# Softplus stretch of a two-direction state-space block: decays three tiles ahead, other items in the stretch, gates and half of the first norm moved into it

### What does this kernel compute?

```python
h = layernorm(x) * (1 + ca) + sa
# _mamba, once forwards and once on the flipped sequence:
xh, z = split(h @ in_proj.T)            # 256 channels each
xc = silu(conv4(xh) + conv_b)
dt, Bm, Cm = split(xc @ x_proj.T)       # 64, 16, 16
delta = softplus(dt @ dt_w.T + dt_b)
state[t] = state[t-1] * exp(delta[t] * A) + (delta[t] * xc[t]) * Bm[t]   # 256 x 16 states
y = sum_s(state * Cm) + xc * Dsk
y = (y * silu(z)) @ out_proj.T
a = layernorm(h + yf + yb) * ln_w + ln_b
x = x + ga * a                          # ga, gb: clamped gates from c @ wmod
h = layernorm(x) * (1 + cb) + sb
x = x + gb * expert_choice_ffn(h)       # 8 experts, the 64 best tokens each, by softmax(h @ Wg)
```

### What does the change do?

The softplus moves to the tile in which the last DT item ends (tile 19, 19 and 23 of the first three units, from `schedule()`). There ScalarE makes the decays of the next two tiles before it and a third after it, and none in the two tiles that follow. The items are put in another order: two tiles of the stretch hold no item (first and third unit) or the two O items (second unit), and in the third unit two Z items go ahead of X and two to the end. The gates go from tile 9 to the tile after the softplus; the two additions of `g0` go from tiles 11 and 13 to tiles 8 and 10 of the second unit. Stages 5 and 6 of the first sequence's norm (statistics of the second layer norm) go to tiles 24 and 25, the others are respaced, and these stages and the additions now stand between the tile's two scans, ahead of the item. For that sequence GpSimd adds epsilon itself, ahead of its power.

```diff
-NORM_AT = {8: 0, 9: 1, 11: 2, 12: 3, 13: 4, 14: 5, 15: 6, 30: 7}
-POW_AT = (9, 15)
+NORM_AT = {9: 0, 10: 1, 12: 2, 14: 3, 16: 4, 24: 5, 25: 6, 30: 7}
+POW_AT = (10, 25)
...
         if u + 1 < NU:
-            items += [("X", 0, u + 1)]
-            items += [(k, j, u - 1) for k, j in LAST_ITEMS] if u > 0 else [("Z", j, u) for j in range(4)]
-            items += [("X", j, u + 1) for j in range(1, 4)]
-            items += [("B", 0, u + 1), ("B", 1, u + 1), ("BT", 0, u + 1)]
-            items += [("DT", j, u + 1) for j in range(4)] + [("Z", j, u + 1) for j in range(4)]
-            items += [("DU", j, u + 1) for j in range(4)]
+            turned = [(k, j, u - 1) for k, j in LAST_ITEMS[0:4]]
+            added = [(k, j, u - 1) for k, j in LAST_ITEMS[4:6]]
+            early = [("X", 0, u + 1)]
+            z = [("Z", j, u + 1) for j in range(4)]
+            x = [("X", j, u + 1) for j in range(1, 4)]
+            steps = [("B", 0, u + 1), ("B", 1, u + 1), ("BT", 0, u + 1)] + [("DT", j, u + 1) for j in range(4)]
+            turns = [("DU", j, u + 1) for j in range(4)]
+            if u == 0:
+                items = early + [("Z", j, 0) for j in range(4)] + x + steps + [None, None] + z + turns
+            elif u + 2 < NU:
+                items = early + turned + x + steps + added + z + turns
+            else:
+                items = early + turned + added + z[0:2] + x + steps + [None, None] + turns + z[2:4]
...
+            if it[0] == "DT":
+                softplus_at[u] = at - NH * DS * u + 1
...
-SP_AT = 22
-GATES_AT, ADD_LN_AT = 9, (11, 13)
+PARTS, ENDS, SP_AT = schedule()
+GATES_AT, ADD_LN_AT = SP_AT[0] + 1, (NH * DS + 8, NH * DS + 10)
...
+                if b == 0:      # rstd_pow, GpSimd
+                    g_.tensor_scalar(rstd[:, rs], mv[:, rs, 1], EPS, None, ALU.add).then_inc(eps_added, 1)
+                    g_.wait_ge(eps_added, pows[0])
...
+                since = t - SP_AT[u] if u + 1 < NU else -1      # ScalarE, every tile
-                elif e + 1 < NT:
+                elif e + 1 < NT and since not in (1, 2):
                     exp_tile(e + 1)
+                if since == 0:
+                    exp_tile(e + 2)
...
-                if e % (DS * NH) == SP_AT and g // DS + 1 < NU:
-                    softplus(g // DS + 1)
+                if since == 0:
+                    softplus(u + 1)
+                    exp_tile(e + 3)
...
                     for n in rows:                               # norm_stage 1 and 6
                         last = nc.vector.bn_aggr(mv[:, n, :], st[:, n, :])
-                    step(last)
-                    nc.vector.tensor_scalar(rstd[:, rs], mv[:, rs, 1], EPS, None, ALU.add).then_inc(var_ready, 1)
+                    if b == 0:
+                        last.then_inc(var_ready, 1)
+                    else:
+                        step(last)
+                        nc.vector.tensor_scalar(rstd[:, rs], mv[:, rs, 1], EPS, None, ALU.add).then_inc(var_ready, 1)
...
                 scan_chunk(e, 0)                                 # VectorE, every tile
...
+                if e in ADD_LN_AT:
+                    add_ln_b(ADD_LN_AT.index(e))
+                if e - NH * DS * (NU - 2) in NORM_AT:
+                    norm_stage(0, NORM_AT[e - NH * DS * (NU - 2)])
                 if e and ENDS[e - 1] is not None:
                     item_v(*ENDS[e - 1])
                 scan_chunk(e, 1)
                 if e == GATES_AT:
                     gates()
-                if e in ADD_LN_AT:
-                    add_ln_b(ADD_LN_AT.index(e))
-                if e - NH * DS * (NU - 2) in NORM_AT:
-                    norm_stage(0, NORM_AT[e - NH * DS * (NU - 2)])
```

More of the change, by code:

```diff
@@ L65, in schedule @@
 def schedule():
-    parts = [[] for _ in range(NT)]
+    parts, softplus_at = [[] for _ in range(NT)], [0] * (NU - 1)
     for u in range(NU):
@@ L70, in schedule @@
         if u + 1 < NU:
-            items += [("X", 0, u + 1)]
-            items += [(k, j, u - 1) for k, j in LAST_ITEMS] if u > 0 else [("Z", j, u) for j in range(4)]
-            items += [("X", j, u + 1) for j in range(1, 4)]
-            items += [("B", 0, u + 1), ("B", 1, u + 1), ("BT", 0, u + 1)]
-            items += [("DT", j, u + 1) for j in range(4)] + [("Z", j, u + 1) for j in range(4)]
-            items += [("DU", j, u + 1) for j in range(4)]
+            turned = [(k, j, u - 1) for k, j in LAST_ITEMS[0:4]]
[11 more added lines that the diff above has]
+                items = early + turned + added + z[0:2] + x + steps + [None, None] + turns + z[2:4]
         at = NH * DS * u
         for it in items:
+            if it is None:
+                at += 1
+                continue
+            if it[0] == "DT":
+                softplus_at[u] = at - NH * DS * u + 1
             for p in range(0, parts_of(it[0]), 2):
@@ L81, in schedule @@
                 at += 1
-        assert at <= NH * DS * (u + 1) - 2
+        assert at <= NH * DS * (u + 1) - 1
     at = NH * DS * (NU - 1)
@@ L90, in schedule @@
     ends = [[it for it, p in row if p == parts_of(it[0]) - 1] for row in parts]
-    return parts, [row[0] if row else None for row in ends]
-PARTS, ENDS = schedule()
-SP_AT = 22
+    return parts, [row[0] if row else None for row in ends], softplus_at
+PARTS, ENDS, SP_AT = schedule()
 DIRECT = [DS * u + s for u, s in [(1, 4), (2, 4)]]
 SCALED = [g for g in range(NG) if g not in DIRECT]
-GATES_AT, ADD_LN_AT = 9, (11, 13)
+GATES_AT, ADD_LN_AT = SP_AT[0] + 1, (NH * DS + 8, NH * DS + 10)
 ORDER = [(k, j, 0) for k, j in FIRST_ITEMS]
@@ L133, in product_at @@
     u, t = divmod(e, DS * NH)
-    if u + 1 == NU or t not in (SP_AT + 1, SP_AT + 2):
+    if u + 1 == NU or t - SP_AT[u] not in (1, 2):
         return None
-    return t - SP_AT - 1
+    return t - SP_AT[u] - 1
 def build_block(nc, x_d, mod_d, wpack_d, bcast_d, dtw_d, w1_d, w2_d, crow_d, out_d):
@@ L280, in build_block @@
         rstd_ready = sem("rstd_ready")
+        eps_added = sem("eps_added")
         lnx_ready = sem("lnx_ready")
@@ L668, in _ @@
                 direct = (e + 1) // NH in DIRECT
+                u, t = divmod(e, DS * NH)
+                since = t - SP_AT[u] if u + 1 < NU else -1
                 if direct:
                     exp_chunk(e + 1, 0)
-                elif e + 1 < NT:
+                elif e + 1 < NT and since not in (1, 2):
                     exp_tile(e + 1)
+                if since == 0:
+                    exp_tile(e + 2)
                 first = g + 1 < NG and (g + 1) % DS == 0
```

### What did one profiled run look like?

The page is one execution under the profiler, slowest core; times in us unless marked ns, Lnnn a source line. Parts: engine busy times, 40 slices in busy tenths (PEclk is TensorE's granted clock), DMA queues, the critical chain, the costliest instruction groups (busy, mean ns, idle before and its releaser), DMA issues.

```text
span 593.3 us, 9187 instructions
## 1 busy us (share of the span) xinstructions
PE 495.7 (84%) x3346; PEld 406.6 (69%) x3346; DVE 465.8 (79%) x709; ACT 439.6 (74%) x835; POOL 339.2 (57%) x159
## 2 busy tenths in 40 slices
PE   3578979996899999698998896788967486999997
PEld 2345856875779677576955676688855375698696
DVE  5856887976988787698899876988999999866422
ACT  2459875999996989999686799987879671374250
POOL 3104655867969777697895767857667573200000
PEclk9988997998999999899999897979989999978999
DMA  8031121221332222123222211312272214000101
GB/s 257 0 115 37 62 81 36 78 78 60 116 107 72 107 72 89 53 81 134 82 72 65 72 76 38 116 67 76 72 215 91 82 42 142 1 1 2 35 1 36
DMA packets 18237, 44.77 MB, mean 75 GB/s; under 512 B 1360, under 2 KB 7632, under 8 KB 17936
## 3 DMA queue, kind: packets, MB, share of 16 engines
q1 hardware_dynamic: 18192, 44.18, 22.3%
HBM read 42.61 MB, written 1.57 MB: 74 GB/s over the span
## 4 chain that ended last, share of the span: by engine, by line
PE 41%; ACT 26%; DVE 23%; issue 7%; POOL 1%; DMA 1%; POOLq 0%; DVEq 0%; ACTq 0%
ACT dBuT L621 12%; PE pro L1260 10%; DVE area L1047 9%; PE yT L1264 9%; PE yT L1260 9%; ACT dA L605 7%; PE dBu L1264 7%; PE dBu L1260 5%; DVE area L1044 3%; PE pro L1264 2%; DVE area L827 1%; ACT th L571 1%; ACT pre L580 1%; DVE pre L1009 1%; ACT area L595 1%
## 5 line engine op out<-in xcount | busy, mean ns | idle before, releaser
L519 POOL TENSOR_TENSOR hc<-area 128x1024 f32<-128x1024 f32 x127 | 302.7, 2389 | 148.1 <-DVE area L1044 87.6
L621 ACT ACTIVATE dBuT<-area,bT 128x256 f32<-128x256 f32 x492 | 208.4, 499 | 8.1 <-PE dBu L1264 8.1
L1264 PE MATMUL dBu<-ident,dBuT 128*128 128x128 f32 x992 | 143.3, 282 | 43.9 <-DVE area L1047 23.5
L605 ACT ACTIVATE dA<-area,Aneg 128x1024 f32<-128x1024 f32 x124 | 141.8, 1144 | 20.3 <-DVE area L1047 13.5
L1264 PEld LDWEIGHTS dBu<-ident,dBuT 128*128 128x128 f32 x992 | 115.1, 145 | 57.5 <-issue 21.2
L1264 PE MATMUL yT<-ident,hc 128*128 128x128 f32 x1024 | 140.7, 283 | 1.7 <-POOL hc L519 1.4
L1264 PEld LDWEIGHTS yT<-ident,hc 128*128 128x128 f32 x1024 | 120.8, 145 | 20.9 <-issue 15.4
L1047 DVE TENSOR_TENSOR_SCAN area<-dA,area,dBu 128x512 f32<-128x512 f32 x62 | 79.2, 1278 | 4.5
L1044 DVE TENSOR_TENSOR_SCAN area<-dA,area,dBu 128x512 f32<-128x512 f32 x62 | 79.2, 1277 | 4.1
L1044 DVE TENSOR_TENSOR_SCAN area<-dA,dBu 128x512 f32<-128x512 f32 x62 | 74.7, 1205 | 9.3 <-PE dBu L1264 8.7
L1047 DVE TENSOR_TENSOR_SCAN area<-dA,dBu 128x512 f32<-128x512 f32 x62 | 74.6, 1204 | 6.0 <-PE dBu L1264 5.5
(11 more groups left out here) (235 smaller groups left out, 598.5 us busy)
## 6 DMA issues: line engine op xcount, KB each, us to landing
area<-bc_rows SPq DMA_DIRECT2D x64, 512.0 KB, 3.6
dBuT<-w_in SPq DMA_DIRECT2D x1, 2048.0 KB, 9.1
wp<-wpack_in SPq DMA_DIRECT2D x1, 1030.0 KB, 7.3
x<-x_in SPq DMA_DIRECT2D x2, 512.0 KB, 6.6
hc<-bcast_in SPq DMA_DIRECT2D x1, 1024.0 KB, 10.5
Bb<-bc_rows SPq DMA_DIRECT2D x2, 512.0 KB, 3.9
out<-x SPq DMA_DIRECT2D x4, 256.0 KB, 2.3
bc_rows<-xdbl SPq DMA_DIRECT2D x4, 128.0 KB, 3.8
```

The source lines that it names most:

```text
L519: g_.tensor_tensor(hc[:, e % 3, :], hs[:, e % 3, :], Cb[:, g % 3, :], ALU.mult).then_inc(hc_done, 1)
L605: nc.scalar.activation(dA[:, e % 3, :], delta[par][:, half, :], ACT.Exp, scale=Aneg[:, dr, half, s:s + 1]).then_inc(da_ready, 1)
L621: return nc.scalar.activation(dBuT[:, SCALED.index(g) % 2, n, :], duT[par][:, n, :], ACT.Copy, scale=bT[:, par, n, s:s + 1])
L1264: return nc.tensor.matmul(out, in_, ident[:, :] if idn is None else idn, start=start, stop=True, is_transpose=True, skip_group_check=True)
```

### How fast was the old version?

| what | value |
|---|---|
| median of 3 runs | 593.84 us (593.10 to 595.65) |
| the profiled execution: its time, its span | 595.13 us, 593.3 us |
| granted TensorE clock, mean | 0.945 |
| busy: PE, DVE, ACT, POOL | 495.7, 465.8, 439.6, 339.2 us (84, 79, 74, 57%) |
| chain that ended last, by engine | PE 41%, ACT 26%, DVE 23%, issue 7% |
| ScalarE: 6 softplus calls; 3 table loads before them, 4 before `exp_tile` | 6.0 us; 3.8 us, 5.1 us |
| VectorE: scans (248 of the usual kind) | 307.7 us, 1204 to 1278 ns each |

### Faster or slower?

Run time went down by 1.1%.

The changed kernel took 0.9892 of the time of the kernel before (95% interval 0.9852 to 0.9932), and in a second measurement 0.9874 (0.9841 to 0.9908): 586.2 us as the median of 4 executions beside 593.84 us. In the first measurement two of the four executions took 599 us at a mean granted TensorE clock of 0.934, and the comparison leaves them out.

The account below looks back on a forecast made before the run. ScalarE was taken to bound the softplus stretch, VectorE the third unit's X stretch. Terms 4 - 0.5 + 3 + 1.5 + 1 - 1 = 8 us, taken from 593.8, gave 586 us; expected 585.8 us, between 580 and 591.

Parts of the forecast that it names:

- Decays ahead take no work from ScalarE and save about 1 us in all: Softplus stretches of all three units: decays made earlier save only short idle times after the stretch, some 1 us.
- The gates leave a chain of 5.7 us: 4 us gained, 0.5 lost where they land: First unit: gates off TensorE's chain gain 4 us; in the softplus stretch, with idle VectorE time, they lose 0.5 us.
- Stages 5 and 6 leave the X stretch of the third unit: 3 us: Third unit's X stretch, VectorE full: these norm stages hold the chain about 4 us, of which 3 us can be had.
- The two O items of the second unit: 1.5 us: Second unit: an O item costs TensorE 1.79 us; moving both under the softplus saves about 1.5 us.
- Two Z items at the end of the third unit: 1 us lost: End of the third unit: two Z items next to the last norm stage cost 1 us.
- a danger to the shared PSUM bank: Norm stages ahead of an item hold back the bank; with delayed scans, about 597 us; slower given a chance of 0.05.

### Why was the prediction right in its sum and wrong in half of its terms?

The main cause of the measured gain (ratio 0.9874, some 7.5 us) is the new place of additions and norm stages of VectorE, between a tile's two scans and ahead of its item, together with an order of items that puts at these tiles items whose tanh VectorE would have waited for. Put back behind the tile's second scan, with all else kept, they make the kernel as slow as before: 1.0019 (0.9981 to 1.0056). Neither half gives it all alone: the new order of items and decays by itself gave 0.9975 (0.9942 to 1.0008), the new place by itself 0.9933 (0.9914 to 0.9953), and the moved work with place and tiles but the old order, the gates left at tile 9, 1.0021 (0.9989 to 1.0053), where with the new order it gave 0.9909 (0.9873 to 0.9945).

The place works in two ways. Ahead of an item the work fills VectorE's wait for the tanh: these waits add up to 36.0 us in the kernel before, 25.8 with the work put back behind the scan and 15.7 in the changed kernel. And the next tile's scan is not held up: at the last norm stage TensorE waits 4.57 us for it in the kernel before and runs at half clock after it, and in the changed kernel it waits 2.16 us, for the bank, and stays at full clock. The clock is part of the gain (0.95 before and 0.97 after, from the first tile's first scan to the last's); its share was not separated.

The steps of the prediction, with "the scans" for the time from the first scan of the first tile to that of the last:

- *Decays ahead take no work from ScalarE and save about 1 us in all.* Not tested alone. ScalarE did as much work as before (438.7 us against 439.6). Decays and order of items together, forecast at 1 + 1.5 - 1 = 1.5 us, saved 0.8 us in the scans (444.6 against 445.3), of it nothing in the first unit's softplus stretch, where ScalarE had been busy 5.96 of 6 us.
- *The gates leave a chain of 5.7 us: 4 us gained, 0.5 lost where they land.* The first half was right: the stretch they left is 3.5 us shorter than with the gates alone put back. The second was the error: the stretch where they land is 3.8 us longer, so no gain of the move is shown. The prediction also has TensorE without new work for all of the 5.7 us, where the trace of before shows it waiting 3.10 us; and it counted VectorE's idle time in the stretch where the gates land, and not that GpSimd runs three multiplications back to back there. Gate products that take 0.28 us undisturbed ended with them after 2.3 us or more, and 5.7 us of gates became 9.9.
- *Stages 5 and 6 leave the X stretch of the third unit: 3 us.* Less, and not theirs alone. Tiles 8 to 30 of that unit took 83.9 us before, 82.5 with the order alone, 80.1 with the whole change and 81.1 with the gates put back: 1.4 to 2.4 us beyond the order, with the other stages' new place and spacing in it.
- *The two O items of the second unit: 1.5 us.* Near: with the order alone, its decays included, tiles 7 to 27 were shorter by 1.1 us.
- *Two Z items at the end of the third unit: 1 us lost.* Twice that with the order alone (18.75 us against 16.50 from tile 30 on), but with the last norm stage ahead of the Z item the same stretch took 14.9 us, a gain of 1.6.
- *What was left out.* The two additions that left the first unit were worth about 1 us there (38.71 us without them against 39.69 with them, both at full clock) and cost nothing where they landed in the run with the gates put back (34.35 us, 34.28 with the order alone). And the place ahead of the item stood in the prediction only as a danger to the shared PSUM bank. The danger is real where the item needs no tanh: ahead of an O item in the old order, one addition cost TensorE 2.89 us of wait and half its clock after it. In the changed kernel it is smaller than the wait that it replaces. Nor does the sum have a term for the clock: in the first unit TensorE waited 3.10 us for the gates and then ran at half clock.

So 8 us were forecast and 6.4 to 7.5 measured, and that they are near is luck: a gain of 3.5 us of which no run shows anything (the gates) stood in for gains that were not counted (the place, the additions, the clock).

### What carries over to other kernels?

Put spare work of an engine that runs its instructions in order ahead of one that will wait anyway, not behind it, and look which instruction that is: here, ahead of a tanh's reader it was free up to the wait, and ahead of a reader that could have gone at once it held up the engine that needed the buffer. Look as well at what stands behind the spare work: behind a tile's second scan it delayed the next scan, for which TensorE waited. Before moving VectorE work into an idle stretch, look at what GpSimd does in it: here idle VectorE time beside a busy GpSimd was not free for instructions with two operands in SBUF (2.3 us against 0.28). And test the parts of such a change together as well as alone: here the place alone gave about half of the gain, the order alone no sure gain, and the moves without the order none.

### What did the runs show of the hardware that was not expected?

The granted TensorE clock falls to 0.5 (1.2 GHz of 2.4) in stretches that are not the same in each execution of one kernel. With the same instructions in the expert stage, the two profiled executions of the changed kernel have, in this order, the first and the second measurement (windows of 20 us, 33 and 32 us after the last tile's first scan):

```profile
520.00:540.00 20.00, 20.00 (x96) 19.31 (x96) 11.69 (x45) 9.56 (x35) 0.00 (x0) 0.50 0.00 1
```

```profile
514.50:534.50 20.00, 19.79 (x132) 19.15 (x131) 13.48 (x53) 11.06 (x39) 0.00 (x0) 0.74 0.01 1
```

The first had done 96 matmuls in the time in which the second did 132, and took 110.6 us from the last tile to the end (597.3 less 486.69) where the second took 101.3. The clock also falls at the same place in both. In the second unit, tiles 7 to 17, both profiled executions of the changed kernel took 36.5 us, where the run with the gates alone put back took 34.35 at full clock; the clock of the changed kernel was 0.89 over 15 us there:

```profile
182.71:198.06 15.35, 13.20 (x57) 8.01 (x56) 13.04 (x11) 12.30 (x24) 12.44 (x5) 0.89 0.21 71
```

Why it falls there and not with the gates put back stays open. Of the kernel before, 19 executions took 589.5 to 595.0 us; the five under 591 us had a mean clock of 0.951, the others 0.942 to 0.948. A difference of 2 us between two traces of this kernel is therefore no finding until the clock of that stretch was looked at.
